# Decoder layer with a routed mixture of experts: the token lists are built in one run on TensorE, and GpSimd's fetches and stores of rows are ordered anew

**Trace summary.** The page is one execution under the profiler, slowest core; times in us unless marked ns, Lnnn a source line. Parts: engine busy times, 40 slices in busy tenths (PEclk is TensorE's granted clock), DMA queues, the critical chain, the costliest instruction groups (busy, mean ns, idle before and its releaser), DMA issues.

```text
span 639.7 us, 13377 instructions
## 1 busy us (share of the span) xinstructions
PE 600.3 (94%) x4039; PEld 523.1 (82%) x4049; DVE 444.9 (70%) x1159; ACT 350.9 (55%) x1120; POOL 315.5 (49%) x399
## 2 busy tenths in 40 slices
PE   7788888999898999999999999997999999998997
PEld 4677676799778999999999999996888887787874
DVE  4695788878857777777777777776698874444324
ACT  2567887643466756666657666664642444443320
POOL 7888886201634333333333333325203787777740
PEclk9899999999999999999999999999999999999899
DMA  5998830040000201010010202050661622233328
GB/s 174 222 164 214 155 47 2 1 154 2 0 1 1 68 2 66 0 49 16 5 61 0 66 0 66 0 174 3 154 183 29 209 84 99 100 107 99 109 68 318
DMA packets 27985, 52.36 MB, mean 82 GB/s; under 512 B 4235, under 2 KB 16011, under 8 KB 27851
## 3 DMA queue, kind: packets, MB, share of 16 engines
q1 hardware_dynamic: 22371, 38.79, 22.7%
q0 software_dynamic: 4512, 12.33, 5.9%
q10 hardware_dynamic: 1056, 0.66, 0.6%
HBM read 39.31 MB, written 12.45 MB: 81 GB/s over the span
## 4 chain that ended last, share of the span: by engine, by line
PE 67%; POOL 11%; DVE 7%; DMA 5%; issue 5%; ACT 3%; another core or an unknown queue 1%; SPq 1%; ACTq 0%; POOLq 0%; DVEq 0%
PE bank L228 46%; POOL yb L1491 3%; PE bank L1134 3%; PE bank L1683 3%; DMA yb<-hx,dst 2%; PE bank L1219 2%; PE bank L1126 2%; POOL xg L1486 2%; DMA hx<-yb 2%; PE bank L499 2%; POOL p L620 2%; PE bank L1611 2%; POOL h L1486 1%; PE bank L515 1%; DMA x<-in 1%
## 5 line engine op out<-in xcount | busy, mean ns | idle before, releaser
L273 POOL TENSOR_TENSOR p_sb<-p_sb,prec 128x256 f32<-128x256 f32 (+1 forms) x128 | 62.1, 506 | 165.7 <-DVE prec L267 165.7
L610 ACT ACTIVATE p<-bank,nmax 128x256 f32<-128x256 f32 (+1 forms) x128 | 52.5, 425 | 20.3 <-DVE nmax L602 19.7
L620 POOL TENSOR_TENSOR p<-p,rec 128x512 f32<-128x512 f32 x48 | 50.1, 1052 | 16.7 <-DVE rec L615 16.4
L1491 POOL DMA_INDIRECT yb<-hx,dst x47 | 48.3, 1028 | 18.9 <-issue 11.0
L228 PE MATMUL bank<-hTh,w3h 128*128 128x512 f32 x128 | 52.8, 413 | 1.9 <-DVE hTl L222 1.9
L228 PE MATMUL bank<-hTh,w3l 128*128 128x512 f32 x128 | 50.5, 394 | 0.0
L228 PE MATMUL bank<-G,xTh 128*128 x188 | 50.3, 350 | 0.0
L228 PE MATMUL bank<-hTl,w3h 128*128 128x512 f32 x128 | 50.0, 391 | 0.0
L1551 ACT ACTIVATE hx<-bank 128x256 f32<-128x256 f32 x47 | 18.0, 384 | 58.2 <-DMA yb<-hx,dst 47.0
L1683 PE MATMUL bank<-wd,hx 88*128 x188 | 50.0, 389 | 0.0
L260 ACT ACTIVATE p_sb<-bank,nmax 128x256 f32<-128x256 f32 x64 | 30.4, 475 | 28.1 <-DVE nmax L253 28.1
(11 more groups left out here) (266 smaller groups left out, 2074.9 us busy)
## 6 DMA issues: line engine op xcount, KB each, us to landing
Gf<-in SPq DMA_DIRECT2D x16, 352.0 KB, 4.8
qk<-staged SPq DMA_DIRECT2D x36, 128.0 KB, 5.7
staged<-qk SPq DMA_DIRECT2D x8, 512.0 KB, 7.9
w<-in SPq DMA_DIRECT2D x16, 256.0 KB, 3.5
wd<-in SPq DMA_DIRECT2D x1, 2816.0 KB
wv<-in SPq DMA_DIRECT2D x9, 256.0 KB, 3.6
wo<-in SPq DMA_DIRECT2D x9, 256.0 KB, 2.8
hx<-yb SPq DMA_DIRECT2D x2, 1024.0 KB, 10.3
```

Of the source, the lines that this page charges most:

```text
L273: pool.tensor_tensor(p, p, r.to_broadcast(p.shape), ALU.mult).then_inc(u.pn, 1)
L610: act.activation(job.probs(n % 2)[:, k, :], job.scores()[:, k, :], ACT.Exp, bias=nmax1[:, n % 2, i:i + 1], accum_out=sums1[:, n % 2, i:i + ...
L620: pool.tensor_tensor(p, p, rec1[:, n % 2, job.stats].unsqueeze(2).to_broadcast(p.shape), ALU.mult)\
L1491: pool.indirect_dma_start(yb[:, :], bass.IndirectOffsetOnAxis(ap=dst[:, s:s + 1], axis=0), ysb[:, s % 4, :], None)\
```

**Timings so far.**

| | us |
|---|---|
| median of 3 runs | 638.48 |
| lowest and highest | 637.43 and 642.37 |
| span of the profiled execution, first to last instruction | 639.7 |

**Reference program.**

```python
x2 = rmsnorm(hid, ln2_w).reshape(-1, h)
probs = jax.nn.softmax(x2 @ gate_w.T, axis=-1)          # 16 experts
top_w, top_i = jax.lax.top_k(probs, 4)
top_w = top_w / jnp.sum(top_w, axis=-1, keepdims=True)
...
routed = jnp.einsum('te,teh->th', wfull, down)
shared = jax.nn.silu(sg) * su @ sh_down_w.T
return hid + (routed + shared).reshape(b, s, h)
```

**Patch.**

**The lists.** The code of a pair is split otherwise: into a part that depends only on the token's tile (8 values, `hi16`) and one that depends only on the row within the tile and the rank. So `Vk` is `Hk` times a constant row (GpSimd, `pool_high`), and `Hk` times a number of each partition (ScalarE, `act_low`); VectorE only builds `Hk` and `Rk`. In `pe_moe` the four `pe_list` now follow each other behind `pe_gate_up(2)`, and `pe_prefix` stands between the two halves of `pe_gate_up(1)`. The softmax's normalisation goes from `dve_probs` to `dve_weights`, since the order of the experts doesn't need it. VectorE's `dve_tokens` comes before the weights, the third portion of the shared expert and `dve_slot_experts`; the third `dve_residual` comes ahead of the stage.

**The rows.** The ring has 20 buffers (those of `xg`, `h` and `hT`), 18 fetches come ahead of the first store, and the other 29 are spread over the first 38 stores. Results go to 8 buffers in `acc`. Fetches signal 8 semaphores and stores 4 in turn, and each waits for the one 8 (or 4) before it. Codes start at 128 tokens, so that an empty row has code 0; `x2d` gets 128 rows more at its start, and SP a third store for these.

```diff
-EARLY_HIGH = {0: (1, 2), 1: (3, 4), 2: (5, 6), 3: (7, 8, 9, 10)}
+EARLY_HIGH = {0: (1, 2), 1: (3,), 2: (4, 5, 6), 3: (7, 8, 9, 10)}
...
-RING = 8
+RING = 20
+FIRST = 18
+SPREAD = 38
+OUTS = 8
+LANES = 8
+PAD = 128
...
-        ysb = hx[:, 0, 0, :].rearrange("p (b d) -> p b d", b=4)
+        ysb = acc
...
-        Hk = [prod[:, i * NT * SLOTS // 2:(i + 1) * NT * SLOTS // 2].bitcast(BF16).rearrange("p (s t) -> p s t", t=NT)
-              for i in range(2)]
+        Hk = [diag[:, i, :, :].rearrange("p k n -> p (k n)")[:, 0:NT * SLOTS // 2].bitcast(BF16).rearrange("p (s t) -> p s t", t=NT)
+              for i in range(TOPK)]
...
+        RG = [xg[:, i, :] for i in range(4)] + [h[:, i, :] for i in range(NT)] \
+            + [hT[:, i // 4, i % 4 * D:(i % 4 + 1) * D] for i in range(NT)]
+
+        x2d = nc.dram_tensor("x2d", [PAD + N, D], F32, kind="Internal").ap()
+        yb = nc.dram_tensor("yb", [TOPK * (PAD + N) + SLOTS * P, D], F32, kind="Internal").ap()
...
-                sp.dma_start(x2d[g * 512:(g + 1) * 512, :].rearrange("(t p) d -> p t d", p=P),
+                sp.dma_start(x2d[PAD + g * 512:PAD + (g + 1) * 512, :].rearrange("(t p) d -> p t d", p=P),
                              h[:, GT * g:GT * (g + 1), :]).then_inc(s_xd, 16)
+            sp.dma_start(x2d[0:PAD, :], h[:, 0, :]).then_inc(s_xd, 16)
...
         def pool_gather(pool, s):
+            if s >= LANES:
+                pool.wait_ge(s_ga[s % LANES], 16 * (s // LANES))
             if s >= RING:
                 pool.wait_ge(n4.tr, TURNED + s - RING + 1)
             pool.indirect_dma_start(RG[s % RING], None, x2d[:, :], bass.IndirectOffsetOnAxis(ap=tok[:, s:s + 1], axis=0))\
-                .then_inc(s_ga[s % RING], 16)
...
         def pool_scatter(pool, s):
+            if s == 0:
+                pool.wait_ge(s_rt, RT_DST)
+            elif s >= OUTS // 2:
+                pool.wait_ge(s_sc[s % (OUTS // 2)], 16 * (s // (OUTS // 2)))
             pool.wait_ge(s_oe3, 2 * H3 + s + 1)
-            pool.indirect_dma_start(yb[:, :], bass.IndirectOffsetOnAxis(ap=dst[:, s:s + 1], axis=0), ysb[:, s % 4, :], None)\
...
+            pool.tensor_copy(hi16[:, 0:NT], cst[:, C_VAL:C_VAL + NT]).then_inc(s_ix, 1)
+
+        def pool_high(pool, k):
+            pool.wait_ge(s_rt, RT_POS + 2 * k + 1)
+            pool.wait_ge(s_yx, 3)
+            pool.tensor_tensor(Vk[k][:, 0, :, :], Hk[k], hi16[:, 0:NT].unsqueeze(1).to_broadcast([P, SLOTS, NT]), ALU.mult)\
+                .then_inc(s_ix, 1)
...
-            pool.wait_ge(s_xd, DONE + 32)
+            for k in range(TOPK):
+                pool_high(pool, k)
+            pool.wait_ge(s_xd, DONE + STORED)
             pool.wait_ge(s_rt, RT_TOK)
-            for s in range(RING + 2):
+            for s in range(FIRST):
                 pool_gather(pool, s)
-            for s in range(SLOTS + 3):
-                if s + RING + 2 < SLOTS:
-                    pool_gather(pool, s + RING + 2)
-                if s >= 3:
-                    pool_scatter(pool, s - 3)
+            due = FIRST
+            for s in range(SLOTS):
+                pool_scatter(pool, s)
+                while due < min(SLOTS, FIRST + -(-(s + 1) * (SLOTS - FIRST) // SPREAD)):
+                    pool_gather(pool, due)
+                    due += 1
...
-            if s >= 4:
-                act.wait_ge(s_sc[s % 4], 16 * (s // 4))
-            act.activation(ysb[:, s % 4, :], YS_PS[s % 2][:, 0:D], ACT.Copy).then_inc(s_oe3, 1)
+            if s >= OUTS:
+                act.wait_ge(s_sc[s % (OUTS // 2)], 16 * (s // (OUTS // 2) - 1))
+            elif s == 0:
+                act.wait_ge(s_rt, RT_TOK)
+                act.wait_ge(s_yx, ADDED)
+            act.activation(ysb[:, s % OUTS, :], YS_PS[s % 2][:, 0:D], ACT.Copy).then_inc(s_oe3, 1)
...
+        def act_low(act, k):
+
+            act.wait_ge(s_rt, RT_POS + 2 * k + 1)
+            act.wait_ge(s_yx, 3)
+            act.activation(Vk[k][:, 1, :, :], Hk[k], ACT.Copy, scale=cst[:, C_VAL + NT + k:C_VAL + NT + k + 1])\
+               .then_inc(s_vl, 1)
...
                 act_silu(act, v)
+                if v in (1, 2):
+                    for k in range(2 * v - 2, 2 * v):
+                        act_low(act, k)
...
-            for ps, w in ((G_PS[v % 2], 0), (U_PS[v % 2], 2)):
+            for i in halves:
+                ps, w = (G_PS, U_PS)[i][v % 2], 2 * i
                 for q in range(KC):
                     mm = matmul3(pe, ps[:, :], (wsh[:, c, w + q, :], wsl[:, c, w + q, :]),
                                  (hTh[:, q, cols], hTl[:, q, cols]), q == 0, q == KC - 1)
-            mm.then_inc(s_gu3, 1)
+            if halves[-1]:
+                mm.then_inc(s_gu3, 1)
...
-            pe.wait_ge(s_rt, RT_POS + 4 * k + 4)
+            pe.wait_ge(s_rt, RT_POS + 2 * k + 2)
+            pe.wait_ge(s_ix, 3 + k + 1)
+            pe.wait_ge(s_vl, k + 2)
             for t in range(NT):
...
             pe_gate_up(pe, 0)
-            pe_gate_up(pe, 1)
+            pe_gate_up(pe, 1, (0,))
             pe_prefix(pe)
+            pe_gate_up(pe, 1, (1,))
             pe_down(pe, 0)
             pe_gate_up(pe, 2)
+            for k in range(TOPK):
+                pe_list(pe, k)
             pe_down(pe, 1)
-            pe_list(pe, 0)
             pe_gate_up(pe, 3)
-            pe_list(pe, 1)
             pe_down(pe, 2)
-            pe_list(pe, 2)
-            pe_list(pe, 3)
+            pe_gate_up(pe, 4)
             pe_down(pe, 3)
-            pe_gate_up(pe, 4)
...
-            dve.tensor_reduce(sums[:, :], pr[:, :, :], AX.X, ALU.add).then_inc(s_rt, 1)
-            dve.wait_ge(s_rt, 5)
-            dve.reciprocal(sums[:, :], sums[:, :]).then_inc(s_rt, 1)
-            dve.wait_ge(s_rt, 6)
-            dve.tensor_tensor(pr[:, :, :], pr[:, :, :], wide(sums[:, :]), ALU.mult).then_inc(s_rt, 1)
...
-            dve.tensor_tensor(val[:, :, :], cst[:, C_VAL:C_VAL + NT * TOPK].rearrange("p (t k) -> p t k", t=NT), posi[:, :, :],
-                              ALU.subtract).then_inc(s_rt, 1)
...
-            dve.wait_ge(s_rt, RT_MASK + 9 + NT)
-            dve.tensor_single_scalar(vhi[:, :, :], val[:, :, :], -64, ALU.bitwise_and).then_inc(s_rt, 1)
-            dve.wait_ge(s_rt, RT_MASK + 12 + NT)
-            dve.tensor_copy(ranked(vhi16), vhi[:, :, :]).then_inc(s_rt, 1)
-            dve.tensor_tensor(ranked(vlo16), val[:, :, :], vhi[:, :, :], ALU.subtract).then_inc(s_rt, 1)
...
             shape = [P, SLOTS, NT]
-            dve.tensor_tensor(Hk[k % 2], slots16, pb16[:, k, :].unsqueeze(1).to_broadcast(shape), ALU.is_equal).then_inc(s_rt, 1)
+            dve.tensor_tensor(Hk[k], slots16, pb16[:, k, :].unsqueeze(1).to_broadcast(shape), ALU.is_equal).then_inc(s_rt, 1)
             dve.tensor_tensor(Rk[k], rows16, row16[:, k, :].unsqueeze(1).to_broadcast([P, P, NT]), ALU.is_equal).then_inc(s_rt, 1)
-            dve.wait_ge(s_rt, RT_POS + 4 * k + 1)
-            for i, v in enumerate((vhi16, vlo16)):
-                dve.tensor_tensor(Vk[k][:, i, :, :], Hk[k % 2], v[:, k, :].unsqueeze(1).to_broadcast(shape), ALU.mult)\
-                   .then_inc(s_rt, 1)
 
...
-            half = prod[:, 448:448 + SLOTS]
-            dve.tensor_tensor(half, LS_PS[:, 0:SLOTS], cst[:, C_DST:C_DST + SLOTS], ALU.add).then_inc(s_rt, 1)
-            dve.wait_ge(s_rt, RT_TOK - 3)
-            dve.tensor_tensor(dst[:, :], LS_PS[:, SLOTS:2 * SLOTS], half, ALU.add).then_inc(s_rt, 1)
+            dve.tensor_copy(trash[:, :], LS_PS[:, 0:SLOTS]).then_inc(s_rt, 1)
             dve.wait_ge(s_rt, RT_TOK - 2)
-            dve.tensor_single_scalar(tok[:, :], dst[:, :], 2, ALU.logical_shift_right).then_inc(s_rt, 1)
+            dve.tensor_tensor(code[:, :], LS_PS[:, SLOTS:2 * SLOTS], trash[:, :], ALU.add).then_inc(s_rt, 1)
             dve.wait_ge(s_rt, RT_TOK - 1)
-            dve.tensor_scalar(tok[:, :], tok[:, :], float(N - 1), None, ALU.min).then_inc(s_rt, 1)
+            dve.tensor_single_scalar(tok[:, :], code[:, :], 2, ALU.logical_shift_right).then_inc(s_rt, 1)
+            dve.scalar_tensor_tensor(trash[:, :], code[:, :], 0.0, cst[:, C_DST:C_DST + SLOTS], ALU.is_equal, ALU.mult).then_inc(s_rt, 1)
+            dve.wait_ge(s_rt, RT_DST - 1)
+            dve.tensor_tensor(dst[:, :], code[:, :], trash[:, :], ALU.add).then_inc(s_rt, 1)
...
+            dve.tensor_reduce(sums[:, :], pr[:, :, :], AX.X, ALU.add).then_inc(s_rt, 1)
+            dve.wait_ge(s_rt, RT_DST + 1)
+            dve.reciprocal(sums[:, :], sums[:, :]).then_inc(s_rt, 1)
+            dve.wait_ge(s_rt, RT_DST + 2)
+            dve.tensor_tensor(pr[:, :, :], pr[:, :, :], wide(sums[:, :]), ALU.mult).then_inc(s_rt, 1)
+            dve.wait_ge(s_rt, RT_DST + 3)
             dve.scalar_tensor_tensor(chosen[:, :, :], left[:, :, :], 0.0, pr[:, :, :], ALU.is_lt, ALU.mult).then_inc(s_rt, 1)
...
+            for k in range(TOPK):
+                dve_rows(dve, k)
             dve_shared(dve, 1)
-            dve_rows(dve, 0)
-            dve_residual(dve, 2)
```

(14 more changed lines are left out.)

70 lines of the change are left out of this document (34 added, 36 removed).

**After the run.** Change in run time: -1.2%.

The changed kernel took 632.7 us in the median (630.81 to 636.05, 4 runs) where the kernel before took 638.12 beside it: a ratio on record of 0.9878 [0.984, 0.9916]. That ratio is not the quotient of these two medians, which is 0.9915; the record doesn't say from which executions of before it is taken. The forecast of 627.1 was too low by 5.6 us; the range of 623.7 to 633.0 held the time.

The account below looks back on a forecast made before the run. GpSimd's fetches and stores were taken to bound the kernel, TensorE's loop close beside. First fetch 483.0 + 125.7 = 608.7, 11.4 us before 620.06; 638.5 - 11.4 = 627.1 us, range 623.7 to 633.0.

Parts of the forecast that it names:

- rival A: Lists: GpSimd gets no product done until VectorE's tables are finished, lists end 1.4 us later, time 628.5; chance 0.15.
- second waits: Slot loop: 71 fetches and stores wait for one more semaphore; taken as 0, at 0.046 us each 3.3 us.
- the two floors: End of the slot loop: GpSimd's start plus 125.7 us, and TensorE's loop at 2.27 us a slot.
- The span lies 1.2 above the median of the runs; carried over as a difference: Final sum: the 11.4 us gain is taken off the runs' median of 638.5, not the profiled span of 639.7.
- GpSimd's sum: Slot loop: GpSimd's 94 fetches and stores take 125.7 us without waiting, from 483.0 to 608.7.
- The two floors lie 0.9 apart, and GpSimd's is the later one: End of the slot loop: GpSimd's last store ends at 608.7, TensorE's loop would allow 607.8.
- the slip of 0.5: Lists on TensorE: they end 0.5 us after 480.92 because GpSimd's products come late.
- the alternating case: Lists: VectorE's table pairs and GpSimd's products exclude each other in turn; products done at 479.2 or 480.3, slip 0 to 0.8.
- B: Slot loop: GpSimd loses less to collisions and TensorE's loop sets the end at 607.3; time 625.7, chance 0.15.
- C: Slot loop: each of 71 second waits costs GpSimd 0.30 us, 21.3 in all; time 648.4, chance 0.04 in full.
- D: Lists: a late table keeps `tok` from coming earlier; only 4.8 us gained, time 633.7; chance 0.11 together with part of C.
- the lists at 6.6 us and the ring at 4.8: Gain by halves: first fetch 6.6 us earlier through the lists; 4.8 us from waits removed in the slot loop.

Follow-up runs that it names:

- vector_early: The changed kernel with each list's tile product back on VectorE and the four lists half a `gate_up` earlier on TensorE; ratio 0.9913 to the kernel before.
- tokens_first: vector_early with VectorE making the list of tokens before the third product of the shared expert; ratio 0.9905 to the kernel before.
- ring_alone: The kernel before with the change's ring of 20, 18 fetches ahead and 8 result buffers, its lists as before; ratio 0.9995 to the kernel before.
- after_again: The changed kernel, unedited, measured a second time in more rounds: 632.62 us against 641.02 for the kernel before, ratio 0.9865.

**Why the prediction was right, and where it was off.**

**Sign and mechanism: right.** Of its five signs of being right four came as written: first fetch near 483 (482.82), lists from 475 to 481 without gaps, no ScalarE waits for stores, 2.27 us from result to result; the fifth nearly, the last store being issued at 608.49 for "near 608". That the measured 632.7 lies within the range is luck. The upper end of 633 was made of rival A's slip and of 3.3 us for second waits, and neither came; what filled the range was the spread of executions and a wrong base. And 632.7 is not below 632.1, to which the prediction had given 0.88. That the two floors lie within 1 us of each other is what vector_early and tokens_first show from both sides.

**The time: off by 5.6 us, in four pieces.** The step that failed most is "The span lies 1.2 above the median of the runs; carried over as a difference". A span is not a run's time: in every run here the time is 1.8 us above the span (630.81 for 629.0). The profiled execution of before had thus taken 641.5 us, 3 above the median it was set beside. It was also long for its granted clock: nine timed executions of before at a mean granted clock of 0.989, which is its own, have spans of 637.1 to 639.0, median 637.7, against its 639.7; three of the changed kernel at that clock have 628.8 to 629.7. So like for like the gain is about 8.7 us, and the 11.4 forecast took some 2 us of that execution's excess for gain; where in its span they lie is not shown. The base was too low as well: the 27 executions of before in the second measurement have a median of 641.02, 2.5 us above the 638.5 from which the forecast subtracts. From there, 641.0 - 8.7 is 632.3, near the 632.7 measured. From the forecast span of 628.3 a time of 630.1 follows.
- 1.8 us: span taken for time (628.3 would be 630.1).
- 1.2 us: taking the difference to the median instead (627.1 for 628.3).
- 0.7 us: the span itself, 629.0 for 628.3; the last store ended at 609.46 for 608.7.
- 1.9 us: the median of runs (632.7) lies above the profiled one (630.81). Its other three executions had granted clocks of 0.989, 0.984 and 0.978 with spans of 629.7, 632.1 and 634.2. The forecast had no term for this, and executions of before spread likewise (635.7 to 642.2 in span).

**GpSimd's sum.** Forecast 125.7 from first fetch to last end, measured 126.6; 1.2 of it is true waiting for ScalarE, the rest of the sum held (97.2 for 97.4 busy). The step "The two floors lie 0.9 apart, and GpSimd's is the later one" was the wrong way round. TensorE's first result came at 505.21 instead of 504.0: the fall of the clock cost 1.7, and the slip of 0.5 did not come. (Before and ring_alone, without that fall, have 503.5; after_again, vector_early and tokens_first, with it, 504.8 to 505.6.) The forecast's own distance from first result to the end (607.8 from 504.04) is 103.8, so TensorE's floor lay at 609.0 and GpSimd's at 482.82 + 125.7 = 608.5; the end came at 609.46. tokens_first shows that an earlier start of GpSimd would have brought nothing.

**Lists and slip.** "I take 0.5" of slip came as 0. Tables began at 473.20, not 472.67, and the last product ended at 478.09 + 1.20 = 479.29, where the alternating case said 479.2. Of the recorded 1.20 us per product, for the 0.76 to 1.04 expected, 0.5 lies beside VectorE's row table (the first product started at 473.63, that table ended at 474.15), which leaves 0.7. The fourth list needed it at 475.48 + 3 x 1.44 = 479.8. The two engines held each other up in turn: VectorE's table took 0.96 us beside a product and 0.35 without. The Trainium skill (SBUF — State Buffer, "Who interferes with whom") says that a VectorE instruction with two SBUF inputs contends with a GpSimd instruction that reads SBUF; the trace agrees, by these numbers. The whole price was hidden under TensorE.

**Rivals.** A (GpSimd shut out): no, it alternated from the first pair. B (TensorE sets the end): nearly, since the first result came 1.2 us late, though without B's gain. C (0.30 us per second wait): no. 45 stores show `issue` of 13.7 us, 0.30 each, as before with one wait; the cost of 71 second waits is 0 within the rows' resolution. D (lists not earlier): no; but its price for the ring alone was right in the profile (615.68 for 615.3), though not in the timed ratio of 0.9995.

**What the prediction did not see** is that the two halves need each other. It priced the lists at 6.6 us and the ring at 4.8 as if they added up from either side. Measured alone they bring 0.15% and 0.05%, both within noise; together 1.35%. At an equal granted clock of 0.989 it is 2 to 3 us each and 8.7 together.

**What to carry to other kernels.**

When two floors lie within a microsecond, an improvement of one engine is worth only the distance to the next floor, so price each half of a change also alone: an earlier start helps an in-order queue only if it has enough buffers to work until the first result arrives. Add a forecast difference to a time of the same kind: first turn the profiled span into a time, and ask whether that execution was typical for its granted clock before taking its whole excess as gain. Where one engine produces for another, the place of the last load in its program is a limit of its own.

**What the runs showed of the hardware that was not expected.**

- TensorE's granted clock fell to 0.50 for 3 to 7 us, in the changed kernel after a stretch without a gap. It did so in the stretch from 479 to 490 in all twelve traces with the new lists, and not in before or in ring_alone, which have the old ones. Splitting the row of lists did not remove it. Other falls, such as those near 446 to 450, came in both kinds. What sets them was not settled.
- A two-input bf16 table of 128 x 376 took VectorE 0.35 us alone and 0.96 beside a GpSimd product; with the product on VectorE a list's tables took 1.13 us instead of 1.49, so giving half of a small job to GpSimd was slower than doing it all on VectorE.
- A second semaphore wait on an indirect DMA of GpSimd adds nothing to the 0.30 us between two of them.
